# Bias added by accumulating stores instead of matmuls, with a finer step plan and halved tile loads, in an eight-core transformer kernel

## The diff under test

The matmul that added the bias row in the Wb stages is gone, with the loads of its operand and the bf16 copy of the bias. Instead GpSimd issues, during stage 0, eight DMAs that fill each 128-row tile of `x2_d` with the float32 bias, and the ffn results of the first two quarters are stored onto it with an accumulating DMA. The ffn normalization of those tiles still takes `xbuf`, which holds no bias. "The same changes" that come with it: the tile loads of phase 1 are two DMAs of half a row each, with a semaphore each; ffn steps on VectorE are cut in two in the plan (`streams`/`streams2`, `mix` halves, `branch`/`branch2`, `norm`/`norm2`), so evictions can fall between the halves; and the transposes and logits of a stage's last column block are due earlier.

```diff
@@ -171,13 +171,13 @@
 def pair_due(st, cb, p):
 
     if cb == 7:
-        return START[st + 1] + 1.9 + 2.05 * p
+        return START[st + 1] - 0.3 + 0.8 * p
     return START[st] + G * 16 * (cb + 1) + 1.9 + 4.1 * p
 
 
 def pair_logits_due(st, cb, p):
     if cb == 7:
-        return START[st + 1] + 3.9 + 2.05 * p
+        return START[st + 1] + 2.1 + 2.05 * p
     return START[st] + G * 16 * (cb + 1) + 5.9 + 4.0 * p
 
 
...
@@ -193,14 +193,15 @@
         steps = [("stats", 3.0), ("logits", 10.0)]
         steps += [(("sink", it), 1.7) for it in range(SINK_ITERS - 1)] + [("coef", 3.0)]
         for u in range(4):
-            steps += [(("streams", u), 4.9)]
-            steps += [(("mix", u, r3), 4.9) for r3 in range(3)] + [(("branch", u), 4.9)]
+            steps += [(("streams", u), 2.2), (("streams2", u), 2.7)]
+            steps += [(("mix", u, r3, half), 2.45) for r3 in range(3) for half in range(2)]
+            steps += [(("branch", u), 2.45), (("branch2", u), 2.45)]
             if q < 2:
-                steps += [(("norm", u), 5.4)]
+                steps += [(("norm", u), 2.4), (("norm2", u), 3.0)]
         clock = max(clock, START[q + 1] + 1.5)
         for name, us in steps:
             if name == "logits":
-                clock = max(clock, START[q + 1] + 8.5)
+                clock = max(clock, START[q + 1] + 6.5)
             while evs and evs[0] + 0.2 <= clock:
                 evs.pop(0)
                 clock += EVICT
...
@@ -505,8 +505,11 @@
             src = xq[128 * n:128 * (n + 1), :] if n < NT else \
                 xk[128 * (n - NT):128 * (n - NT + 1), :]
             if n >= 3:
+                sp.wait_ge(s_ap, 2 * (n - 2) - 1)
+            sp.dma_start(xt[:, n % 3, 0:2048], src[:, 0:2048]).then_inc(d_x[n % 3], 16)
+            if n >= 3:
                 sp.wait_ge(s_ap, 2 * (n - 2))
-            sp.dma_start(xt[:, n % 3, :], src).then_inc(d_x[n % 3], 16)
+            sp.dma_start(xt[:, n % 3, 2048:4096], src[:, 2048:4096]).then_inc(d_x2[n % 3], 16)
         def load_slice(k):
             st, cb, w4 = k // 32, (k // 4) % 8, k % 4
             src = wo_bf_d if st < 2 else wbt_bf_d
...
@@ -523,13 +526,6 @@
         def load_xs(c):
             st, cb = c // 8, c % 8
             src = xq if st < 2 else x2_d
-            if st >= 2:
-                if c == 16:
-                    sp.wait_ge(d_pcs, 16)
-                if c >= 18:
-                    sp.wait_ge(s_mm, 4 * (c - 2) + 4)
-                sp.dma_start(brow[:, c % 2, :], bias_bf_d[:, 512 * cb:512 * (cb + 1)]
-                             ).then_inc(d_br[c % 2], 16)
             for t in range(4):
                 e = 4 * c + t
                 tile = 4 * (st % 2) + t
...
@@ -606,7 +602,6 @@
         g.dma_start(mask[:], dmask[:]).then_inc(d_mask, 16)
         g.wait_ge(s_st, 17)
         g.dma_start(wrpp_bf[:].rearrange("p c n -> p (c n)"), wrppt[:]).then_inc(d_wrpp, 16)
-        g.dma_start(bias_bf_d[:], biasb[:]).then_inc(d_pcs, 16)
         for k in range(6, 8):
             g.wait_ge(s_fq, k - 5)
             load_quarter(k)
...
@@ -640,6 +635,12 @@
                     cast_piece(done if done < 32 else done - 1)
                 done += 1
 
+
+        for k in range(NT):
+            g.wait_ge(s_mm, 1 + 3 * k)
+            g.dma_start(x2_d[128 * k:128 * (k + 1), :], biasb[:].broadcast_to([128, D])
+                        ).then_inc(d_bi, 16)
+
         def load_in(t16):
             q, u = t16 // 4, t16 % 4
             src = x1_d if q < 2 else x3_d
...
@@ -656,11 +657,16 @@
 
         def store_out(t16):
             q, u = t16 // 4, t16 % 4
-            dst = x2_d if q < 2 else y
             tile = 4 * (q % 2) + u
             g.wait_ge(s_mx, 16 * (t16 + 1))
-            g.dma_start(dst[128 * tile:128 * (tile + 1), :], xbuf[:, out_slot(t16), :]
-                        ).then_inc(d_xo[out_slot(t16)], 16)
+            if q < 2:
+                if t16 == 0:
+                    g.wait_ge(d_bi, 16 * NT)
+                g.dma_start(x2_d[128 * tile:128 * (tile + 1), :], xbuf[:, out_slot(t16), :],
+                            accum_op=ALU.add, max_dma_last_dim=8192).then_inc(d_xo[out_slot(t16)], 16)
+            else:
+                g.dma_start(y[128 * tile:128 * (tile + 1), :], xbuf[:, out_slot(t16), :]
+                            ).then_inc(d_xo[out_slot(t16)], 16)
 
         load_in(0)
         load_in(1)
...
@@ -840,11 +846,7 @@
                 f = 8 * w4 + ff
                 ins = pe.matmul(psm[t][:], actT[st % 2][:, f, 128 * t:128 * (t + 1)],
                                 wsl[k % 4][:, ff, :], start=(f == 0),
-                                stop=(f == NF - 1 and st < 2))
-            if w4 == 3 and st >= 2:
-                pe.wait_ge(d_br[c % 2], 16 * ((c - 16) // 2 + 1))
-                ins = pe.matmul(psm[t][:], onesb[0:1, :], brow[0:1, c % 2, :],
-                                start=False, stop=True)
+                                stop=(f == NF - 1))
             if w4 == 3:
                 ins.then_inc(s_mm, 1)
             elif t == 3:
...
@@ -1334,6 +1336,8 @@
         def tile_stats(n):
             v.wait_ge(d_x[n % 3], 16 * (n // 3 + 1))
             for g8 in range(8):
+                if g8 == 4:
+                    v.wait_ge(d_x2[n % 3], 16 * (n // 3 + 1))
                 ins = v.bn_stats(bn6[:, n % 2, g8, :], xt[:, n % 3, 512 * g8:512 * (g8 + 1)])
             ins.then_inc(s_bn, 1)
             v.wait_ge(s_bn, n + 1)
...
@@ -1568,6 +1572,8 @@
                             ALU.add).then_inc(s_dv, 1)
             n_dv[0] += 1
             for n in range(1, 4):
+                if n == 2:
+                    yield PLAN[(t16 // 4, ("streams2", u))]
                 v.wait_ge(s_dv, n_dv[0])
                 ins = v.scalar_tensor_tensor(xp[:], xbuf[:, sl, 1024 * n:1024 * (n + 1)],
                                              hpp[:, u, 0, n:n + 1], xp[:], ALU.mult, ALU.add)
...
@@ -1577,10 +1583,10 @@
                 else:
                     ins.then_inc(s_xp, 1)
 
-        def mix_round(t16, r3):
+        def mix_round(t16, r3, half):
 
             u = t16 % 4
-            for i in range(4):
+            for i in range(2 * half, 2 * half + 2):
                 j = (i + 1 + r3) % 4
                 dst = xbuf[:, out_slot(t16), 1024 * i:1024 * (i + 1)]
                 if r3 == 0:
...
@@ -1595,6 +1601,8 @@
             u = t16 % 4
             v.wait_ge(s_y, t16 + 1)
             for i in range(4):
+                if i == 2:
+                    yield PLAN[(t16 // 4, ("branch2", u))]
                 dst = xbuf[:, out_slot(t16), 1024 * i:1024 * (i + 1)]
                 v.wait_ge(s_mx, 16 * t16 + 8 + i + 1)
                 v.scalar_tensor_tensor(dst, psy[:], hpp[:, u, 1, i:i + 1], dst, ALU.mult,
...
@@ -1630,6 +1638,8 @@
         def norm_stats(t8):
             v.wait_ge(s_mx, 16 * (t8 + 1))
             for g8 in range(8):
+                if g8 == 4:
+                    yield PLAN[(t8 // 4, ("norm2", t8 % 4))]
                 ins = v.bn_stats(bnn[:, g8, :],
                                  xbuf[:, out_slot(t8), 512 * g8:512 * (g8 + 1)])
             ins.then_inc(s_dv, 1)
...
@@ -1661,21 +1671,22 @@
                 for u in range(4):
                     t16 = 4 * q + u
                     yield PLAN[(q, ("streams", u))]
-                    streams(t16)
+                    yield from streams(t16)
                     for r3 in range(3):
-                        yield PLAN[(q, ("mix", u, r3))]
-                        mix_round(t16, r3)
+                        for half in range(2):
+                            yield PLAN[(q, ("mix", u, r3, half))]
+                            mix_round(t16, r3, half)
                     yield PLAN[(q, ("branch", u))]
-                    mix_branch(t16)
+                    yield from mix_branch(t16)
 
         def norm_side():
             for t8 in range(8):
                 q, u = t8 // 4, t8 % 4
                 yield PLAN[(q, ("norm", u))]
-                norm_stats(t8)
-
-                yield PLAN[(q, ("streams", u + 1), "end")] if u < 3 else \
-                    PLAN[(q, ("norm", u), "end")] + 0.7
+                yield from norm_stats(t8)
+
+                yield PLAN[(q, ("streams2", u + 1), "end")] if u < 3 else \
+                    PLAN[(q, ("norm2", u), "end")] + 0.7
                 norm_bias(t8)
 
         def main():
...
```

More of the change, by code:

```diff
@@ L219, in stream_t_due @@
 def stream_t_due(t16):
-    return PLAN[(t16 // 4, ("streams", t16 % 4), "end")] + 1.3
+    return PLAN[(t16 // 4, ("streams2", t16 % 4), "end")] + 1.3
 def norm_t_due(t8, fg):
     q, u = t8 // 4, t8 % 4
-    end = PLAN[(q, ("norm", u), "end")]
+    end = PLAN[(q, ("norm2", u), "end")]
     if u == 3:
@@ L263, in build_program @@
     wbt_bf_d = nc.dram_tensor("wbt_bf_d", [32, 128, 4096], BF16, kind="Internal").ap()
-    bias_bf_d = nc.dram_tensor("bias_bf_d", [1, D], BF16, kind="Internal").ap()
     wbr_bf_d = nc.dram_tensor("wbr_bf_d", [128, 8192], BF16, kind="Internal").ap()
```

(9 more changed lines are left out.)

## The program it belongs to

```python
x = x + attention(LN(x), Wqkv, Wo)   # 32 query heads, 1 shared key/value head of 128, causal, ALiBi
x = x + ffn(LN(x))
x = x + (LN(x) @ weight.T + bias)    # weight 4096 x 4096, bias 4096
x = x + ffn(LN(x))

def ffn(x):                          # 4 streams of 1024 per row, wd = 4096
    xn = x * rsqrt(mean(x * x) + eps)
    H_res  = (1 - g) * I + g * sinkhorn_50_iterations(xn @ W_res.T + H_res_base)   # 4 x 4 per row
    H_pre  = softmax(xn @ W_pre.T + H_pre_base)
    H_post = softmax(xn @ W_post.T + H_post_base)
    y = (sum_n x_stream[n] * H_pre[n]) @ W_branch                                  # 1024 x 1024
    return H_res @ x_streams + y * H_post                                          # per row
```

## The kernel as it stood

| | |
|---|---|
| median of three runs | 2429.86 us |
| profiled execution, its own time | 2432.48 us |
| its span, slowest core (all cores) | 2430.9 us (2413.3 to 2430.9) |
| TensorE busy | 2201.6 us (91%) |
| VectorE busy | 1583.0 us (65%) |
| ScalarE busy | 1174.3 us (48%) |
| mean granted TensorE clock, per core | 0.959 to 0.977 |
| chain that ended last | PE 68%, DVE 15%, DMA 6%, issue 6%, ACT 5% |
| stages 0 to 3 of phase 3, matmuls of L841 | about 1208 to 2256 us |
| DMA share in 0:100, 100:200, 200:300 us | 0.93, 0.90, 0.66 |
| DMA share in 1260:1320, 1320:1400 us | 0.69, 0.73 |

### One profiled run, no edit

One profiled execution on the slowest core, in us unless ns is written; L12 is line 12 of the kernel. 1 busy time (PEld: TensorE's weight loads), 2 busy tenths in 40 slices (PEclk: granted clock), 3 DMA queues, 4 the chain that ended last, 5 costly groups with the idle time before them and its releaser, 6 DMA issues.

```text
span 2430.9 us, 49206 instructions; the slowest of 8 cores (2413.3 to 2430.9 us)
## 1 busy us (share of the span) xinstructions
PE 2201.6 (91%) x18320; PEld 1321.4 (54%) x18320; DVE 1583.0 (65%) x3072; ACT 1174.3 (48%) x1604; POOL 120.1 (5%) x235
## 2 busy tenths in 40 slices
PE   3788899999999999998999999998999999999649
PEld 3777655667776677766544444444444444444313
DVE  5778545667776777777210068973889638883686
ACT  4888633455665566656322233554235542432332
POOL 0000111111110111000000000000000000000000
PEclk9999999999999999999999999999999999999878
DMA  8997588877779888786767686776758577695403
GB/s 239 293 289 282 145 132 119 125 123 117 120 120 116 113 121 121 122 105 79 243 208 225 208 277 208 247 249 201 248 188 289 203 247 236 189 308 204 156 6 133
DMA packets 87976, 446.99 MB, mean 184 GB/s; under 512 B 10848, under 2 KB 11008, under 8 KB 60160
## 3 DMA queue, kind: packets, MB, share of 16 engines
q0 software_dynamic: 26080, 164.85, 37.1%
q1 hardware_dynamic: 61664, 278.99, 34.9%
HBM read 482.80 MB, written 136.32 MB: 255 GB/s over the span
## 4 chain that ended last, share of the span: by engine, by line
PE 68%; DVE 15%; DMA 6%; issue 6%; ACT 5%; DVEq 0%; ACTq 0%; SPq 0%; POOLq 0%
PE psm L841 30%; PE psq L739 16%; PE pss L764 7%; PE pv L780 6%; DVE bn L1337 4%; PE psD L926 3%; DVE probs L1388 2%; DMA xt<-xk 2%; PE psy L941 2%; DMA xt<-xq 1%; DVE Tb L1528 1%; PE psF L865 1%; DMA wkv_bf<-wkv 1%; ACT ln_bf L1026 1%; DVE ub L1526 1%
## 5 line engine op out<-in xcount | busy, mean ns | idle before, releaser
L841 PE MATMUL psm<-wsl,actT 128*128 128x512 bf16 x4096 | 933.0, 383 | 2.8 <-DMA wsl<-wbt_bf_d 2.8
L1388 DVE TENSOR_TENSOR probs<-pss,mask 128x1024 f32<-128x1024 f32 (+6 forms) x585 | 534.4, 939 | 200.8 <-PE pss L764 175.1
L841 PEld LDWEIGHTS psm<-wsl,actT 128*128 128x128 bf16 x4096 | 392.0, 99 | 459.3 <-issue 31.5
L1074 ACT ACTIVATE probsT<-probs 128x1024 bf16<-128x1024 f32 (+1 forms) x436 | 455.2, 1048 | 382.5 <-DVE probs L1388 377.1
L739 PE MATMUL psq<-lnT_own,wq_bf 128*128 128x512 bf16 x2048 | 510.1, 382 | 8.8 <-issue 4.5
L1401 DVE TENSOR_TENSOR xs<-psm,xs 128x512 f32<-128x512 f32 x128 | 87.7, 687 | 336.6 <-PE psm L841 210.8
L780 PEld LDWEIGHTS pv<-vt,probsT 128*128 128x128 bf16 x3446 | 229.2, 98 | 115.9 <-issue 32.3
L780 PE MATMUL pv<-vt,probsT 128*128 128x129 bf16 x3446 | 270.3, 221 | 23.5 <-issue 10.3
L1090 ACT ACTIVATE xb<-xs,nm 128x512 bf16<-128x512 f32 x128 | 92.5, 723 | 408.4 <-DVE xs L1401 408.4
L764 PE MATMUL pss<-q_bf,kfm 128*128 128x128 bf16 x3446 | 265.7, 220 | 16.7 <-ACT q_bf L1052 7.4
L739 PEld LDWEIGHTS psq<-lnT_own,wq_bf 128*128 128x128 bf16 x2048 | 185.4, 98 | 163.1 <-issue 14.0
(11 more groups left out here) (167 smaller groups left out, 1754.8 us busy)
## 6 DMA issues: line engine op xcount, KB each, us to landing
wsl<-wo_bf_d SPq DMA_DIRECT2D x64, 1024.0 KB, 6.7
wsl<-wbt_bf_d SPq DMA_DIRECT2D x64, 1024.0 KB, 6.9
xt<-xk SPq DMA_DIRECT2D x24, 2048.0 KB, 10.2
wq_bf<-wq POOLq DMA_DIRECT2D x128, 256.0 KB, 7.0
wo_bf_d<-wo POOLq DMA_DIRECT2D x32, 1024.0 KB, 10.4
wbt_bf_d<-wbt POOLq DMA_DIRECT2D x32, 1024.0 KB, 11.1
x_d<-xs SPq DMA_DIRECT2D x128, 256.0 KB, 7.7
xbuf<-x_d POOLq DMA_DIRECT2D x14, 2048.0 KB, 12.2
```

The costliest lines, as they stand in the source:

```text
L841: ins = pe.matmul(psm[t][:], actT[st % 2][:, f, 128 * t:128 * (t + 1)], wsl[k % 4][:, ff, :], start=(f == 0), stop=(f == NF - 1 and st < 2))
L1074: act.activation(probsT[:, n % 3, 0:w], probs[:, n % 2, 0:w], AF.Exp, scale=SLOPES[h]).then_inc(s_ex, 1)
L1388: ins = v.tensor_tensor(probs[:, n % 2, 128 * pos:128 * (pos + cnt)], pss[n % 2][:, 128 * pos:128 * (pos + cnt)], mask[:, 128 * b:128 * (b ...
```

## Timing with the edit

Faster: a run takes 0.66% less time than it did.

The changed kernel takes 2413.28 us, the median of its five runs (2408.17 to 2673.21), against 2429.86 us before: a ratio of 0.9934, 95% interval 0.9905 to 0.9963. That is 0.66%, or 16 us, faster. The forecast was 34 us. In two of the five runs of each kernel a part of the cores was slower (2525 us and more, in the changed kernel with a granted clock of 0.81 to 0.82 on four cores), and every ratio in this document leaves such runs out.

The account below looks back on a forecast made before the run. The prediction took TensorE to set the pace in the two bias stages, short of work only at stage changes. It summed 2430 - 24.6 - 8 - 4 + 3 to about 2396 us, range 2370 to 2420.

Parts of the forecast that it names:

- halved tile loads: Phase 1: statistics of the first half overlap the second load, next load starts about 2 us sooner; 8 us gained, an estimate.
- finer plan steps and earlier pairs: Stage changes: they can only win back TensorE's idle, 23.8 us for xbT and 23.0 us for actT; 4 us gained.
- bias matmuls removed: The two bias stages, where TensorE sets the pace: 64 matmuls of 385 ns go, a straight cut of 24.6 us.
- fills added in stage 0: The 16 MB bias fill goes into a stage with DMA share 0.7 where TensorE never waited for weights; costs nothing.
- x2 stores accumulate: Eight 2 MB stores: if accumulating doubles 10.9 us, four loads come about 10 us late, partly covered by slack; 3 us lost.
- The named way to slower: Accumulating stores take four times as long, VectorE stalls 15 us at four tiles; 60 us lost, about 2454 us; chance 0.04.

## Looking back

### Why the prediction was wrong

The forecast was a gain of 34 us (2430 to 2396 us) and the gain was 16 us, measured at 2413.28 us. The direction was right and the time lay inside the stated range, but the size was half of what was forecast, and it came about as the sum of two large terms that the forecast counted as nearly nothing. That they nearly cancelled, and that the sign came out right, is luck.

The main cause of the small gain is the bias fill. Eight writes of 2 MB, put into stage 0, take 72 us of DMA time in a stage whose own transfers already took 169 of its 247 us; the weight slices and residual rows came late, TensorE stood or ran at a lower clock, and stage 0 went from 247.4 to 287.3 us. With the fills and accumulating stores taken out and the bias matmuls put back, all else as in the changed kernel, stage 0 was 247.4 us and the kernel stood at 0.9759 of the time before; the whole change stands at 0.9934. So the new way of adding the bias costs 43 us (42 by the lengths of the stages; the ratios alone leave some 24 us to either side), and the plan steps, pair order and halved loads that came with it gain 59.

The parts add up along a chain of kernels, each differing from the one above in one part (1% is 24.3 us; the ratios of the first two have intervals of about half a per cent and a per cent to each side, so their shares are rough). The fourth column is the change in the summed lengths of stages 0 to 3 and the tail in the profiled executions, which leaves phase 1 and attention out:

| step | ratio to the kernel before | change | stages and tail | forecast |
|---|---|---|---|---|
| halved tile loads | 0.9947 | -13 us | +2 us (phase 1: -10) | -8 |
| finer plan steps and earlier pairs | 0.9759 | -46 us | -51 us | -4 |
| bias matmuls removed | 0.9685 | -18 us | -15 us | -24.6 |
| fills added in stage 0 | 0.9856 | +42 us | +34 us | 0 |
| x2 stores accumulate | 0.9934 | +19 us | +23 us | +3 |

- "The bias fill goes into a stage with DMA share 0.7 where TensorE never waited for weights, so nothing" failed, and it is the largest miss. A share of 0.7 leaves 0.3 x 247 = 74 us free, and the fills need 72. Free time on average is not free time when a burst of weight loads falls on it. Beside the fills, a 1 MB slice of Wo landed in 13.9 us in stage 0 (median, core 4) against 6.3 us before, and the stage's own transfers took 189 us of DMA time in place of 169. TensorE waited 33.1 us for slices. With plain stores, the kernel stands at 0.9856 with the fills and at 0.9685 without.
- "Finer plan steps and earlier pairs can only win back stage-change idle, 4 us" failed the other way. With bias matmuls in both kernels, stages 1 and 2 went from 283.5 to 261.3 and from 294.5 to 272.8 us, 22 us each. The waits for xbT and actT of 23.8 and 23.0 us were read from the profile and then discounted to 4, on the ground that they are idle time at a change of stage. They were not: of the 23.0 us for actT, three waits of 4.04 us lie in the course of stage 1 and three of 3.63 us in stage 2 (core 4), and with the new plan none of the six is left. Besides, TensorE slows after idling: in stage 1 of that core the granted clock was 0.96 before and 1.00 with the new plan, and TensorE's busy time fell from 264.4 to 256.1 us for the same matmuls. Over stages 1 and 2 of that core, 28 of the 43 us gained were standing time and 15 us were busy time. Which of the two, plan steps or earlier pairs, gave how much was not separated; the earlier due times concern only the last column block of a stage, and four of the six waits lie 74 us or more before the end of their stage.
- "Accumulating may double the landing of the x2 stores, late loads are covered by slack, 3 us lost" was right on the doubling (22.5 us against 10.9) and on the delay that follows (9 us in the one case followed), and wrong on the slack. Plain stores over the same fills made stages 1 and 2 each 9 us shorter. The ring of three buffers had no slack here: the next load waited 46.5 us in two instances for the store, ScalarE, which runs in fixed order, waited 37.8 us for the buffer, and TensorE waited behind ScalarE's copies of xbT, 24.6 us against 6.5 us with plain stores. So the 12.3 us of bias matmuls that left stage 2 bought nothing there: it took 273.6 us without them and 272.8 us with them and plain stores.
- "Removing 64 matmuls of 385 ns is a straight cut of 24.6 us" was right in kind, too large in size: with nothing put in their place, stages 2 and 3 became 8.3 + 7.0 = 15.3 us shorter. In stage 2 of one core TensorE's idle time rose by 2.1 us as they went and its granted clock fell from 1.00 to 0.99, so a part of the rest became waits and lower clock.
- "Halved loads give 8 us in phase 1" held: phase 1 was 9.9 us shorter with them alone, 11.3 us in the changed kernel.
- The named way to slower, store delays that stall VectorE in its fixed order, did occur in a weaker form, at 19 us instead of 60: the stores took twice as long and not four times, and the engine that held TensorE up was ScalarE. The larger danger, the fill, was dismissed.

In the changed kernel a group of eight matmuls right after a 5.56 us wait for a slice took 3.57 us at a granted clock of 0.50, the lower of the two levels, where a group of eight took 1.89 us at 1.00 (both core 4). The Trainium skill, "TensorE: Matmul & The Clock Gate", Part 1, says that a clock gate lowers the array's clock when TensorE has idled and has just two states, 1.2 and 2.4 GHz. The trace agrees.

### What to carry to other kernels

Work taken off the busiest engine is paid for where its replacement lands: sum the DMA time of every added transfer (here an accumulating store took twice the landing time of a plain one) and set it against what the stage's own transfers take; here a further 0.3 on a share of 0.7 cost 35 to 40 us. Look up where in a stage the waits of the limiting engine lie, and price them in full, and more where its clock falls after idling, before calling a reordering a detail. When a change bundles several parts, time each alone: here the bundle's 16 us hid a gain of 59 and a loss of 43, and the fastest correct kernel of this study, at 0.9759, is the one that keeps the bias matmuls.

### What the runs showed of the hardware that was not expected

- The fills, DMAs that copy within DRAM, were dear for their size. They moved 16.8 MB in 72 us of the time of 16 engines (16 KB packets of 1094 ns in the median, core 4) where the plain 16 KB packets between DRAM and the ffn buffers took 625 ns in stage 1 of the kernel before. The fills ran beside the stage's own loads; what one takes on idle DMA engines was not measured.
- Accumulating doubled the time of a packet for its size: in stage 1 of core 4 the 8 KB accumulating packets took 628 ns in the median, the plain 8 KB packets of the weight loads 309 ns, and plain 16 KB packets 625 ns in the kernel before. The Trainium skill, "DMA: Bandwidth & Descriptors", section "SDMA does more than copy", lists elementwise adding as an inline operation of the DMA engine. The trace shows that here it is not free.
- With the fills in attention and the DMA engines 98.7% busy by one queue, TensorE stood 86.6 us in three groups of matmuls without any wait of the program that the profile shows ("issue"), against 17.9 us before (core 4; attention of that core took 80 us longer than with the fills from rows of xq). The trace points to late instructions: in each of the 36 such gaps over 0.5 us, 78 us in all, a packet of the DMA queue that carries instructions had ended 0.6 to 1.6 us before TensorE went on, which holds for about one moment in twelve if moments are taken at random. On cores 0 and 7 the same holds for all 33 and all 31 gaps. That is a coincidence in time; no run changed the instruction transfers.
- A late load costs TensorE more than the time that it stands. The windows view of stage 0 as a whole, core 4, first before, then changed:

```profile
1152.90:1400.40 247.50, 246.65 (x1542) 125.04 (x1543) 33.01 (x48) 76.13 (x155) 0.00 (x0) 1.00 0.69 219
```

```profile
1144.60:1438.90 294.30, 259.38 (x1548) 127.89 (x1549) 32.88 (x48) 76.39 (x156) 4.14 (x8) 0.94 0.89 241
```

For the same matmuls TensorE was busy 12.7 us longer at a mean granted clock of 0.94, on top of 34 us more of standing.
